# Softmax maxima of the transposed scores: a second TensorE product in place of two stack rows filled by DMA

### What does this kernel compute?

```python
x = x + L0_xattn(_layernorm(x), ctx_768, ...)        # layer 0 attention, then a projection
x = x + L0_ffn(_layernorm(x), ...)                   # gated FFN, inputs and weights rounded to FP4 blocks
x = x + L1_xattn(_layernorm(x), ctx_768, mask, ...)  # layer 1 attention
x = x + L1_ffn(_layernorm(x), ...)                   # 8-bit inputs, ternary weight

# inside each attention; x (16, 256, 256), context (16, 256, 192)
attn = jnp.einsum('bhnd,bhmd->bhnm', q * scale, k)
attn = jax.nn.softmax(attn, axis=-1)
out = jnp.einsum('bhnm,bhmd->bhnd', attn, v)
```

### What was edited?

The maxima no longer go to the stacks. `m_parts` becomes 64 columns per group and tile, of which 40 (`MWIDE`) are transposed, with the unused ones zero; `m_T` holds them on 40 partitions, head j of the pair at partition 32 j. A constant `m_pick`, made by GpSimd at the start, selects the rows of one pair (both parts, times 64), and `scores_t` adds them by a second product into the same bank. The k stack's constant rows and the loads by DMA are gone. The schedule is now given by tables: layer 1 has six groups of two pairs and one of four, and layer 0's transposed scores begin at step 4. Several `keep_busy` are removed, and some work is put at other places.

```diff
-MROW = SROW + 2
+GMAX = 4
+MROW = 2 * GMAX
+MWIDE = HB + MROW
-GROUP = (4, 4)
+GROUPS = (((0, 4), (4, 4), (8, 4), (12, 4)),
+          ((0, 2), (2, 2), (4, 2), (6, 2), (8, 4), (12, 2), (14, 2)))
-LAG = (7, 7)
+SHIFTED_AT = ({4: (0, 1), 5: (2,), 6: (3,), 9: (4, 5), 10: (6,), 11: (7,), 13: (8, 9), 14: (10,), 15: (11,),
+                17: (12,), 18: (13,), 19: (14,), 20: (15,)},
+              {4: (0,), 6: (1, 2), 7: (3, 4), 8: (5,), 9: (6,), 10: (7,), 13: (8, 9), 14: (10,), 15: (11,),
+               16: (12,), 17: (13,), 18: (14,), 19: (15,)})
+TURNED_AT = ({4: (0,), 9: (1,), 13: (2,), 17: (3,)},
+             {3: (0,), 6: (1,), 7: (2,), 8: (3,), 13: (4,), 15: (5,), 17: (6,)})
+VALUES_AT = ({6: (0,), 8: (1,), 11: (2,), 12: (3,), 15: (4,), 17: (5,), 19: (6,), 21: (7,)},
+             {7: (0,), 8: (1,), 10: (2,), 12: (3,), 15: (4,), 17: (5,), 19: (6,), 20: (7,)})
...
             def scores_t(l, n, busy=0):
...
-                if p % GROUP[l] == 0:
-                    pe.wait_ge(sem(f"m_stack{l}{b}{p // GROUP[l]}"), 32)
-                    pe.wait_ge(sem(f"ones_set{b}"), 1)
+                pe.wait_ge(sem("m_pick_set"), 4)
+                wait_read(pe, f"M{l}{f}")
                 for c in range(T):
                     for j, name in enumerate(names):
-                        rows = slice(j * HROW, j * HROW + MROW)
-                        last = nc.tensor.matmul(bank_of(name)[:, c * N:(c + 1) * N],
-                                                stack["k"][b][rows, p, c * P:(c + 1) * P],
-                                                stack["q"][b][rows, p, :], start=True, stop=True)
+                        rows = slice(j * HROW, j * HROW + SROW)
+                        nc.tensor.matmul(bank_of(name)[:, c * N:(c + 1) * N],
+                                         stack["k"][b][rows, p, c * P:(c + 1) * P],
+                                         stack["q"][b][rows, p, :], start=True, stop=False)
+                    for j, name in enumerate(names):
+                        rows = slice(j * HB, j * HB + MROW)
+                        last = nc.tensor.matmul(bank_of(name)[:, c * N:(c + 1) * N], m_pick[rows, h, :],
+                                                m_T[l][rows, f, :], start=False, stop=True)
...
-            def load_max(l, b, f):
-                wait_read(sp, f"M{l}{b}{f}")
-                g = GROUP[l]
-                for j in range(2):
-                    row = j * HROW + SROW
-                    sp.dma_start(stack["q"][b][row:row + 2, f * g:(f + 1) * g, :],
-                                 m_T[l][b][j * 2 * g:(j + 1) * 2 * g, f, :]).then_inc(sem(f"m_stack{l}{b}{f}"), 16)
...
# tensor: o_rows(0, 0) moves from behind attend(0, 17) to ahead of attend(0, 14); in layer 1:
-            scores(1, 0, 5)
-            keep_busy(12)
             late_query(1)
-            max_t(1, 0, 0)
+            attend(1, 5)
             late_query_features(1)
-            keep_busy(8)
-            attend(1, 6)
-            keep_busy(8)
-            attend(1, 7, 12)
-            keep_busy(24)
-            attend(1, 8, 8)
-            attend(1, 9, 12)
-            for n in range(10, 11 + LAG[1]):
+            for n in range(6, 17):
                 attend(1, n)
             o_rows(1, 0)
...
# gpsimd
-            weight_grid(2)
-            inverse_deviation("F", 0)
+            weight_grid(2, lambda: inverse_deviation("F", 0))
...
# vector, layer 0
             weight_amax(1, "up")
+            weight_scale(1)
             maxima(0, 4)
+            maxima(0, 5)
             parts_lo("k", 1, 1)
-            maxima(0, 5)
-            weight_scale(1)
...
-            for n in range(11, 16):
+            for n in range(11, 15):
                 maxima(0, n)
+            outputs(0, 0)
+            maxima(0, 15)
             weight_step(2)
...
-            outputs(0, 0)
             add_projection(0)
```

More of the change, by code:

```diff
@@ L43 @@
 SROW = 3 * D
-MROW = SROW + 2
+GMAX = 4
+MROW = 2 * GMAX
+MWIDE = HB + MROW
 MSC = 64.0
-MSC_PAIR = 2.0 ** 41 * (1 + 0x5400 / 2.0 ** 23)
 SCALE = float(D) ** -0.5
@@ L156, in two_layers @@
         negmax = [per_batch(f"negmax{l}", [P, T, 2, NP]) for l in (0, 1)]
-        m_parts = [per_batch(f"m_parts{l}", [P, NP // GROUP[l], T, 2, 2, GROUP[l]], F16) for l in (0, 1)]
-        m_T = [per_batch(f"m_T{l}", [4 * GROUP[l], NP // GROUP[l], N], F16) for l in (0, 1)]
+        m_parts = [sb(f"m_parts{l}", [P, len(GROUPS[l]), T, 2 * HB], F16) for l in (0, 1)]
+        m_T = [sb(f"m_T{l}", [MWIDE, len(GROUPS[l]), N], F16) for l in (0, 1)]
+        m_pick = sb("m_pick", [P, GMAX, P], F16)
         probs = sb("probs", [P, 8, T * N])
@@ L203, in wait_read, with group_of @@
             eng.wait_ge(sem(f"bank_read{at(name) % SHARED}"), at(name) // SHARED + 1)
+        def group_of(l, n):
+            f = max(f for f, (first, size) in enumerate(GROUPS[l]) if first <= n)
+            return f, n - GROUPS[l][f][0]
         rounds = [(l, b) for l in (0, 1) for b in batches]
@@ L295, in scores, with scores_t @@
                             filled(last, name)
-            def scores_t(l, b, p, busy=0):
+            def scores_t(l, n, busy=0):
+                b, p = n // NP, n % NP
+                f, h = group_of(l, n)
                 names = [f"T{l}{b}{2 * p + j}" for j in range(2)]
@@ L338, in attend, with max_t @@
                     scores(l, n // NP, n % NP)
[L339 to L351, removed]
+                for f in TURNED_AT[l].get(n, ()):
+                    max_t(l, f)
+                for m in SHIFTED_AT[l].get(n, ()):
+                    scores_t(l, m, busy)
+                for g in VALUES_AT[l].get(n, ()):
+                    values(l, g // 4, g % 4)
+            def max_t(l, f):
+                pe.wait_ge(sem(f"m_parts_ready{l}"), f + 1)
+                transpose16(f"M{l}{f}", [m_parts[l][:, f, t, 0:MWIDE] for t in range(T)], MWIDE)
             def o_rows(l, b, busy=0):
@@ L496, in _ @@
             attend(0, 4)
+            attend(0, 5)
             features("k11", w_kv1, ctxT[1], (CK, CK))
-            attend(0, 5)
             attend(0, 6)
+            attend(0, 7)
             tokens("v11", ctxT[1], w_kv1, (CK, CK), C)
-            keep_busy(16)
-            attend(0, 7, 16)
             for n in range(8, 12):
                 attend(0, n)
-            for n, p, k in ((12, 0, 0), (13, 0, 1), (14, 1, 0), (15, 1, 1)):
-                weight_t(0, p, k)
-                attend(0, n)
+            weight_t(0, 0, 0)
+            attend(0, 12)
+            weight_t(0, 0, 1)
+            attend(0, 13)
+            o_rows(0, 0)
+            weight_t(0, 1, 0)
+            attend(0, 14)
+            weight_t(0, 1, 1)
+            attend(0, 15)
+            project_t(0)
             attend(0, 16)
             attend(0, 17)
-            o_rows(0, 0)
+            project(0)
             attend(0, 18)
+            weight_t(1, 0, 0)
             attend(0, 19)
-            project_t(0)
+            weight_t(1, 0, 1)
             attend(0, 20)
[L515 to L519, removed]
             weight_t(1, 1, 0)
             weight_t(1, 1, 1)
-            attend(0, 24)
+            attend(0, 21)
             o_rows(0, 1, 24)
@@ L561, in _ @@
             attend(1, 4)
-            scores(1, 0, 5)
-            keep_busy(12)
             late_query(1)
-            max_t(1, 0, 0)
+            attend(1, 5)
             late_query_features(1)
-            keep_busy(8)
-            attend(1, 6)
-            keep_busy(8)
-            attend(1, 7, 12)
-            keep_busy(24)
-            attend(1, 8, 8)
-            attend(1, 9, 12)
-            for n in range(10, 11 + LAG[1]):
+            for n in range(6, 17):
                 attend(1, n)
             o_rows(1, 0)
-            for n in range(11 + LAG[1], 18 + LAG[1]):
+            for n in range(17, 21):
                 attend(1, n)
@@ L590, in fill_stack @@
             def fill_stack(w, l, b):
[L592 to L595, removed]
+                if l > 0:
                     for j in range(2):
@@ L655, in _ @@
             fill_stack("q", 0, 1)
-            load_max(0, 0, 0)
             sp.wait_ge(sem("down_padded"), 1)
@@ L666, in _ @@
                     load(f"m{b}", m_in[b][:, :], mask[b].rearrange("(t p) -> p t", p=P))
-            load_max(0, 0, 1)
-            for f in range(2):
-                load_max(0, 1, f)
             for w, b in (("k", 0), ("k", 1), ("q", 0)):
@@ L675, in _ @@
             fill_late(0, 0)
+            fill_late(0, 2)
             wait_read(sp, "q110")
             fill_late(0, 1)
-            load_max(1, 0, 0)
+            sp.wait_ge(sem("q1_hi1"), 2)
+            fill_late(1, 0)
             wait_read(sp, "q111")
             fill_late(1, 1)
-            load_max(1, 0, 1)
-            for f in range(NP // GROUP[1]):
-                load_max(1, 1, f)
             for b in batches:
@@ L792, in attend @@
             def attend(l, n):
[L794 to L798, removed]
+                for f in TURNED_AT[l].get(n, ()):
```

(82 more changed lines are left out.)

### What did one profiled run look like?

How to read it: one execution, slowest core, us unless ns; L and a number is a source line. 1 busy time by engine, 2 the same in 40 slices (tenths; PEclk the granted TensorE clock), 3 DMA queues, 4 the chain that set the end, 5 groups by cost and what they waited for, 6 DMA issues and landing times.

```text
span 175.9 us, 3388 instructions; the slowest of 8 cores (171.0 to 175.9 us)
## 1 busy us (share of the span) xinstructions
PE 140.9 (80%) x1226; PEld 95.8 (54%) x1226; DVE 128.5 (73%) x272; ACT 80.1 (46%) x154; POOL 61.4 (35%) x86
## 2 busy tenths in 40 slices
PE   5839999793599679989898899997998697885512
PEld 5727877471244246676766567787675553342300
DVE  2273758999898772794898887577869589666493
ACT  2112437314959876932353223424202278778300
POOL 8050342959899979910060030404010000001010
PEclk9985999999659999999999999999999999999965
DMA  4892379059000011120000000006002200000011
GB/s 83 224 260 75 78 182 250 17 77 300 2 4 3 5 47 48 30 63 0 0 0 0 0 2 4 0 0 89 4 0 49 48 2 6 2 2 0 6 60 60
DMA packets 14195, 9.14 MB, mean 52 GB/s; under 512 B 3745, under 2 KB 13729, under 8 KB 14178
## 3 DMA queue, kind: packets, MB, share of 16 engines
q1 hardware_dynamic: 10752, 6.36, 15.2%
q10 hardware_dynamic: 3426, 2.56, 5.8%
HBM read 5.18 MB, written 0.52 MB: 32 GB/s over the span
## 4 chain that ended last, share of the span: by engine, by line
PE 30%; issue 21%; DVE 17%; POOL 11%; ACT 9%; DMA 8%; SPq 2%; DVEq 0%; POOLq 0%; ACTq 0%
PE banks L269 7%; ACT probs L790 5%; DVE negmax L1178 5%; DMA q_stack<-m_T 4%; DMA xr<-in_x 4%; PE banks L464 4%; PE banks L235 3%; PE banks L254 3%; PE banks L291 2%; PE banks L245 2%; POOL wf L997 2%; POOL w_grid L1001 2%; POOL w_quantized L1010 2%; POOL wf L983 2%; PE banks L328 2%
## 5 line engine op out<-in xcount | busy, mean ns | idle before, releaser
L1178 DVE TENSOR_REDUCE negmax<-banks 128x2 f32<-128x512 f32 x64 | 40.5, 683 | 10.0 <-PE banks L291 10.0
L790 ACT ACTIVATE probs<-banks 128x512 f32<-128x512 f32 x64 | 34.1, 602 | 12.0 <-PE banks L309 11.9
L464 PE MATMUL banks<-ident 128*128 128x128 f16 x326 | 22.7, 227 | 2.1 <-POOL ident L1039 2.0
L464 PEld LDWEIGHTS banks<-ident 128*128 128x128 f16 x326 | 20.2, 102 | 5.3 <-issue 2.6
L269 PE MATMUL banks<-w_gu,f_qT 128*128 128x352 f32 x64 | 20.1, 462 | 0.7 <-ACT f_qT L698 0.7
L291 PE MATMUL banks<-k_stack,q_stack 48*128 48x256 f16 x128 | 13.0, 285 | 8.5 <-ACT probs L790 5.0
L328 PE MATMUL banks<-probs,v_aug 128*32 128x256 f32 x256 | 18.0, 400 | 2.0 <-ACT oT L823 1.0
L269 PEld LDWEIGHTS banks<-w_gu,f_qT 128*128 128x128 f32 x64 | 11.8, 190 | 6.8 <-ACT f_qT L698 1.2
L309 PE MATMUL banks<-q_stack,k_stack 50*128 50x256 f16 x128 | 12.4, 281 | 3.0 <-DMA q_stack<-m_T 1.9
L1022 POOL TENSOR_TENSOR hq<-h_grid,h_scale 128x704 f32<-128x704 f16 x4 | 5.6, 1408 | 25.6 <-DVE h_grid L76 25.6
L966 POOL TENSOR_TENSOR rstd_L<-var_eps_L,minus_half 128x2 f32<-128x2 f32 x2 | 1.4, 696 | 36.6 <-DVE var_eps_L L1099 36.6
(11 more groups left out here) (131 smaller groups left out, 243.2 us busy)
## 6 DMA issues: line engine op xcount, KB each, us to landing
k_stack<-k_parts SPq DMA_DIRECT2D x24, 64.0 KB, 2.6
q_stack<-q_parts SPq DMA_DIRECT2D x14, 64.0 KB, 3.8
nat_gate<-in_L_ffn_w_down SPq DMA_DIRECT2D x1, 704.0 KB, 5.6
nat_gate<-in_L_ffn_w_gate SPq DMA_DIRECT2D x1, 640.0 KB, 5.4
nat_up<-in_L_ffn_w_up ACTq DMA_DIRECT2D x1, 640.0 KB, 5.9
xr<-in_x SPq DMA_DIRECT2D x2, 256.0 KB, 6.7
out<-y SPq DMA_DIRECT2D x4, 128.0 KB, 1.8
w_kv<-in_L_xattn_kv_w ACTq DMA_DIRECT2D x2, 192.0 KB, 7.9
```

The costliest lines, as they stand in the source:

```text
L464: nc.tensor.matmul(dst[:, 0:P], ident16[:, :], ident16[:, :], start=True, stop=True)
L790: read(nc.scalar.activation(probs[:, h % 8, :], bank_of(name), ACT.Exp, scale=SCALE), name)
L1178: read(nc.vector.tensor_reduce(negmax[l][b][:, :, j, p], bank_of(name).rearrange("p (t k) -> p t k", t=T), AX_X, ALU.max, negate=True), name)
```

### How long did it take before?

| | |
|---|---|
| time, median of 3 (lowest, highest) | 178.5 us (176.53, 178.59) |
| the profiled execution's own time | 177.74 us |
| its span, first to last instruction, slowest core | 175.9 us |
| spans of the eight cores | 171.0 to 175.9 us |
| TensorE matmul busy | 140.9 us (80%) |
| VectorE busy | 128.5 us (73%) |
| ScalarE busy | 80.1 us (46%) |
| GpSimd busy | 61.4 us (35%) |
| share of the ending chain: DMA q_stack<-m_T | 4.1% |

### Did it help?

Change in run time: +17.2%.

The changed kernel took 208.22 us (median of four, 206.73 to 209.02) against 177.51 us (176.21 to 178.59) for the kernel before on the same chip: ratio 1.1718, 95% interval 1.165 to 1.1787. A change of 8.5 us down was forecast; it came 31 us up.

What follows compares the result with a forecast made beforehand. Layer 1's chain of waits was taken to pass four times through the loads of the maxima, with layer 0's projection and rstd also held up. Savings of 6 and 2.5 us gave 178.5 - 6 - 2.5 = 170.0 us, range 166.0 to 174.5.

Steps and rivals of the forecast that it cites:

- the price of the added products: Attention, TensorE: the second scores_t products cost 0.22 us more per pair, 3.5 us per layer.
- the 4.5 us in which TensorE was free: Layer 0: its early pairs move to 28:44, where TensorE has 4.5 us free.
- The rival with the right sign: TensorE keeps a low clock longer without fillers, its 7 us of added products join the path: about 179 us; slower 0.04.
- Layer 1 saves 6 us: Layer 1's attention: a TensorE product replaces the loads of the maxima; next step near 156.5, was 164.84; 6 us counted.
- the maxima were forecast to end: Layer 1, VectorE: maxima started at 123.72 and ended at about 152.4; forecast to end near 149.
- The forecast's own end of the stage: Layer 1: after maxima end near 149, parts, transpose, two pairs, values and copy put the last output copy near 155.
- Layer 0 saves 2.5 us: Layer 0: outputs ahead of the last maximum and rstd between the grid's halves bring projection and rstd forward; 2.5 us counted.
- The grid on GpSimd: Layer 0: the rstd at 71.26 stands behind the grid on GpSimd, free at 70.92; placing it between the halves helps.

### Why was the prediction wrong?

The prediction was 170.0 us, range 166.0 to 174.5, with a chance of 0.85 for faster by over 2%. The kernel became slower by 17%, 208.22 us against 177.51.

**The main cause, shown.** The added products are laid out for another tile size of TensorE's array (the share of its rows that one product takes) than the products they alternate with: 8 rows at partitions 0 and 32 against 48 rows at 0 and 64, four changes per pair of heads, 32 pairs. After each change the next two products start later: two start every 0.215 us at full clock and every 0.33 us at half, where they start every 0.11 and 0.21 us without a change. With the same products put over 40 rows at partitions 0 and 64, so that the tile size never changes within a pair (the kernel on 64-row tiles, below), the kernel took 186.9 us, and the mean clock rose from 0.81 to 0.91. With 32 rows at 0 and 32, which keeps the changes, it took 208.1 us.

The changes cost twice: their own time, and TensorE's clock, which in layer 1's attention is 1.2 GHz from about 156 us to the stage's end, so that a product takes up to twice as long. With eight filler products per pair in the kernel, which keep the mean clock at 0.93 to 0.95, the second products cost 13.8 us (200.5 less 186.6); without fillers they cost 27.1 (208.2 less 181.1). The 200.5 and the 181.1 are single executions. How the changes bring the clock down is not shown. A full TensorE is not enough for it: with the products added alone to the kernel before, one core had TensorE busy for 19.96 of 20 us in layer 1 at a clock of 1.00, and with the fillers TensorE was as busy in layer 1's attention as without (0.94 to 0.97 of the time, 0.94 to 0.96 without) at a higher clock (0.90 to 1.00, 0.63 to 0.68 without).

The Trainium skill, TensorEngine Tiling (Array Packing), section Tiling Modes, says: "Changing tiling mode (not just tile) drains the TensorE". These traces agree, with some 0.105 us per change at full clock (0.215 less 0.11).

**The step that failed: the price of the added products.** The prediction read from eight products in 0.61 us and four in 0.39 that a second set of four costs 0.22 us per pair, 3.5 us per layer. That figure is right for four products of the same tile size: with the product on 64-row tiles the eight took 0.44 us (four steps of 0.11). But the added ones are of another kind. The measured price was 0.64 us per pair at full clock (0.86 less 0.22), three times the term, some 10 us per layer, and more at half clock (1.31 us for the eight). To read a row of one shape as the price of another shape was the mistake; the diff shows both the start partitions (0 and 32 against 0 and 64) and the rows. The sum then had no term for the price at all. For layer 0 the 4.5 us in which TensorE was free between 28 and 44 were given as the room for it, while the measured price is some 10 us; for layer 1 no reason was given.

The price of a change stood in the trace of the kernel before. Its four products over 48 or 50 rows take some 0.22 us until the next ones over 48 or 50 rows start, and 0.32 to 0.33 us until products over 128 rows start:

```profile
145.54 0.39 PE L309 MATMUL banks<-q_stack,k_stack 50*128 50x256 f16 x4 [0.61 <-DMA q_stack<-m_T]
145.75 0.40 PE L291 MATMUL banks<-k_stack,q_stack 48*128 48x256 f16 x4
145.97 0.40 PE L309 MATMUL banks<-q_stack,k_stack 50*128 50x256 f16 x4
146.30 1.07 PE L328 MATMUL banks<-probs,v_aug 128*32 128x256 f32 x16
```

The difference, some 0.10 us, is the price that was measured per change afterwards.

**The rival with the right sign: too small, and its reason only a part.** The prediction named a lower clock with the fillers gone as its strongest way to a slower time, at about 179 us, and gave slower a chance of 0.04. The clock was the multiplier: in layer 1 TensorE was busy 10 of 10 us at 0.50 of its clock. Its 7 us of added products were priced at the wrong 0.22 us, and 170 and 7 make 177, so 2 us of the 179 have no source. The missing fillers are not the whole reason: with the fillers of the old schedule still there, the added products brought one core's clock to 0.817 and its span to 199.4 us, and the middle of the eight spans from 172.1 to 187.8 us, about half of the way to the changed kernel's 202.5. They do have a part in it, as the prediction feared: there seven of the eight cores kept the full clock in layer 1's attention, in the changed kernel none did. With 15 us of fillers added to the changed kernel the clock came back to 0.93, while the time only came down to 200.5 us. Without the second product and without fillers the clock was 0.90, with fillers 0.95, and before it was 0.96.

**"Layer 1 saves 6 us": the DMA wait went, the saving did not come.** Exponentials did start sooner, 9.6 us after the first maximum and not 13.9, and 8.1 us with the product on 64-row tiles. But the maxima were forecast to end 25 us after their start, and they did not get denser: in the kernel on 64-row tiles they took 32.8 us (129.14 to 161.97), before 28.6. VectorE worked 2.3 us more in that time. Its reductions waited 6.7 us for TensorE's scores, the wait ahead of the first included, and 4.4 before. It also waited six times for its own last reduction, 1.4 us in all, as the groups of two pairs are split into their parts right behind their last maximum. The reductions' waits on 64-row tiles, then before:

```profile
  PE banks L306: 6.7, 5
  DVE negmax L1182: 1.4, 6
...
  PE banks L291: 4.4, 5
```

So what was saved ahead of the first exponential was lost again on the way to the last maxima. With the second product left out altogether, the new schedule took 181.1 us, no less than the 177.5 of before, and its layer 1 attention 40.7 to 40.9 us over the eight cores, against 39.7 to 41.5. So in these runs the schedule by itself brought nothing. How much of that is the lower clock (0.83 in this stage) and how much the order of the steps was not separated: with fillers the stage had the full clock on seven cores and took 40.2 to 40.5 us there, but the fillers were on the chain of waits. The forecast's own end of the stage was added up wrong, too: from 149 its terms give 153.9 and not 155.

**"Layer 0 saves 2.5 us": missed too.** Even without the second product the projection was added 47.0 to 49.9 us after the first maximum over the eight cores (on the slowest 23.62 to 73.50), where it was 45.4 to 46.3. Two things of the trace stand beside it: the weight scale now placed ahead of the fifth pair's maxima, which on the slowest core start 12.7 us after the first (10.6 before), and a mean clock of 0.79 in the stage, 0.92 before. Their shares were not tried. The grid on GpSimd, read as what held up the rstd at 71.26, did not hold it in the trace before: GpSimd was free at 70.92 and waited another 0.34 us for VectorE's variance.

**Sum of the loss.** By the times, 208.2 to 186.9 us is for the changes of tile size (21 us, with what they do to the clock); 186.9 to 181.1 for the second products' own work (6 us); 181.1 to 177.5 for the schedule, the missing fillers and the forecast gains that did not come (4 us). The last two rest on one execution of the kernel without the product, whose others took 184.9 to 186.5 us. By the middle of the eight cores' spans in the profiled executions (202.5, 181.7, 178.8 and 172.1 us) the three parts are 21, 3 and 7 us. Only the first is firm.

### What carries over to other kernels?

Before a small product is put between others on TensorE, compare the tiles they use, by rows and start partition, and not only their columns: pad it to the neighbours' tile size with zero rows if that avoids a change. Price an added product by rows in which the two kinds alternate. When there are none, look in the trace for any place where products on tiles of another size follow, and add that difference for each change (here 0.1 us at full clock). And when TensorE gets fuller in a stage, count one with its products at half clock as the other outcome, not the added work alone.

### What did the runs show of the hardware that was not expected?

- A busy TensorE does not always keep its clock. In layer 1's attention of the changed kernel it was busy in 10.00 of 10 us at a granted 0.50; in the kernel before it was busy in 3.7 to 4.6 of 5 us between 140 and 155 at 1.00. The Trainium skill, TensorE: Matmul & The Clock Gate, section Part 1, says that the clock is set by how busy the engine has been recently; what the profile counts as busy did not tell it here.
- The fall differs from core to core. With the products added to the kernel before, one core held 1.00 from 140 to 170 us and another fell to 0.50 before 150 and stayed there to the end, with the same program in the same execution: 180.9 and 199.4 us. In layer 1 seven cores held it and one did not.
- Halving the number of tile changes took 0.21 us off each pair (0.86 to 0.65) and nothing off the slowest core's time (210.4 us); removing them within the pair took 21 us off. Why the clock stays down with half of them is open.
